# One normalised tile of each group from VectorE to ScalarE, and the sigmoid of a and b one group further back

## What was changed

ScalarE now normalises tile 7 of group n, at the head of its loop step n, with an activation that takes scale and bias per partition; VectorE's operation for it is gone. The sigmoid of a and b at the end of ScalarE's step n is that of group n-3 instead of n-2.

```diff
+            def normalise(v, pairs):
+
+                act.wait_ge(norm_ready, pairs)
+                act.sem_inc(act_gate, 1)
+                at = v % 2 * GT + GT - 1
+                A.activation(x_in[:, v % NX1, GT - 1], x_in[:, v % NX1, GT - 1], ACT.Identity,
+                             scale=norm1[:, v // 2 % 2, 0, at:at + 1], bias=norm1[:, v // 2 % 2, 1, at:at + 1]).then_inc(xn_own, 1)
+
             def body1(r):
                 for u in range(U1):
                     n = r * U1 + u
+                    if valid(n):
+                        normalise(u, r * (U1 // 2) + u // 2 + 1)
                     for half in range(2):
...
-                    m, v = n - 2, (u - 2) % U1
+                    m, v = n - 3, (u - 3) % U1
                     if valid(m):
                         act.wait_ge(prod_ready, m + 1)
-                        rm = chunk_of(r, u, 2)
+                        rm = chunk_of(r, u, 3)
                         act.wait_ge(at_psum, 4 * rm + 4)
...
                     if even:
                         chain(11)
-                    m, v = n - 3, u - 3
-                    if valid(m):
-                        dve.wait_ge(norm_ready, (r * (U1 // 2) + v // 2) + 1)
-                        V.tensor_scalar(x_in[:, v % NX1, GT - 1], x_in[:, v % NX1, GT - 1],
-                                        norm1[:, v // 2 % 2, 0, v % 2 * GT + GT - 1:v % 2 * GT + GT],
-                                        norm1[:, v // 2 % 2, 1, v % 2 * GT + GT - 1:v % 2 * GT + GT],
-                                        ALU.mult, ALU.add).then_inc(xn_own, 1)
                     if even:
                         chain(12)
```

## The computation

```python
x = x + conv(_ln_c(x), ...)            # _ln_c: (v - mean) / sqrt(var + 1e-6) over the channels
# conv:
a = sigmoid((x @ Wa1 + ba1) * (x @ Wa2 + ba2))      # 16 channels
b = sigmoid((x @ Wb1 + bb1) * (x @ Wb2 + bb2))      # 16 channels
g = sigmoid(x @ Wg + bg)                            # 128 channels
z = einsum('bikc,bkjc->bijc', a, b)
return g * (_ln(z, ln2_g, ln2_b) @ Wz + bz)
...
t = t + ffn(_ln_t(t), ...)             # tokens chosen by a softmax over all tokens, 64 experts, top 8
```

## The kernel as it stood

| what | value |
|---|---|
| time, median of 3 runs | 2914.31 us (2913.3 to 2914.92) |
| the profiled execution's own time | 2909.01 us |
| its span | 2907.3 us |
| busy over the span: PE, VectorE, ScalarE, GpSimd | 85%, 86%, 46%, 63% |
| busy from 500 to 700 us (200 us of the first pass): PE, VectorE, ScalarE, GpSimd | 186.02, 187.74, 147.52, 165.95 us |
| DMA share and rate from 500 to 700 us | 0.87, 276 GB/s |
| granted TensorE clock from 500 to 700 us | 1.00 |

### One profiled run, no edit

One profiled execution on the slowest core, in us unless ns is written; L12 is line 12 of the kernel. 1 busy time (PEld: TensorE's weight loads), 2 busy tenths in 40 slices (PEclk: granted clock), 3 DMA queues, 4 the chain that ended last, 5 costly groups with the idle time before them and its releaser, 6 DMA issues. The chain is left out here.

```text
span 2907.3 us, 73777 instructions
## 1 busy us (share of the span) xinstructions
PE 2459.2 (85%) x16595; PEld 2059.6 (71%) x16595; DVE 2511.9 (86%) x9891; ACT 1338.0 (46%) x3008; POOL 1836.7 (63%) x2714
## 2 busy tenths in 40 slices
PE   5999999999999977888888888888888888877716
PEld 4888888888888865776767766666767777666514
DVE  6999999999999952999899998899999999999950
ACT  3877777777777751333333333333333333333300
POOL 5988888888888854665566655555556656555420
PEclk9999999999999988999999999999999999899957
DMA  5988888888888854887778877778878878799806
GB/s 169 286 278 279 275 276 276 274 279 277 274 280 278 276 205 132 292 291 264 271 272 271 283 269 253 256 262 275 276 262 282 283 267 283 253 328 335 301 25 236
DMA packets 276382, 763.57 MB, mean 263 GB/s; under 512 B 45594, under 2 KB 78812, under 8 KB 275932
## 3 DMA queue, kind: packets, MB, share of 16 engines
q1 hardware_dynamic: 246988, 740.20, 75.8%
q10 hardware_dynamic: 28560, 19.35, 2.3%
q0 software_dynamic: 512, 0.53, 0.1%
HBM read 472.00 MB, written 287.97 MB: 261 GB/s over the span
## 5 line engine op out<-in xcount | busy, mean ns | idle before, releaser
L523 POOL TENSOR_SCALAR arena<-arena 128x128 f32<-128x128 f32 x1792 | 859.7, 493 | 198.1 <-DVE arena L826 198.1
L1307 PE MATMUL psum<-w_all,arena 128*128 128x192 f32 x4096 | 910.2, 328 | 0.1
L589 POOL TENSOR_TENSOR arena<-arena 128x512 f32<-128x512 f32 x256 | 326.1, 1274 | 614.3 <-DVE arena L997 405.9
L721 ACT ACTIVATE arena<-psum 128x1024 f32<-128x1024 f32 x256 | 262.0, 1023 | 856.2 <-PE psum L1378 846.5
L1307 PEld LDWEIGHTS psum<-w_all,arena 128*128 128x128 f32 x4096 | 627.8, 194 | 39.2 <-ACT arena L670 0.4
L1304 PE MATMUL psum<-ident,arena 128*128 128x128 f32 x2048 | 566.8, 277 | 80.3 <-ACT arena L670 57.7
L1032 DVE BATCH_NORM_STATS2 arena<-arena 128x6 f32<-128x128 f32 x2048 | 504.4, 282 | 31.8 <-POOL arena L591 27.6
L853 DVE BATCH_NORM_STATS2 arena<-arena 128x6 f32<-128x128 f32 x2048 | 506.5, 279 | 0.4 <-issue 0.3
L1378 PE MATMUL psum<-w_exp,arena 128*128 128x64 f32 x4096 | 501.1, 277 | 0.0
L1378 PEld LDWEIGHTS psum<-w_exp,arena 128*128 128x128 f32 x4096 | 495.0, 198 | 0.0
L1304 PEld LDWEIGHTS psum<-ident,arena 128*128 128x128 f32 x2048 | 288.6, 141 | 132.3 <-issue 122.0
(11 more groups left out here) (186 smaller groups left out, 3273.9 us busy)
## 6 DMA issues: line engine op xcount, KB each, us to landing
arena<-in_x_dram SPq DMA_DIRECT2D x512, 512.0 KB, 5.0
gate_dram<-arena SPq DMA_DIRECT2D x256, 512.0 KB, 5.3
arena<-gate_dram SPq DMA_DIRECT2D x256, 512.0 KB, 5.8
out_dram<-arena SPq DMA_DIRECT2D x256, 512.0 KB, 3.2
arena<-aT_dram SPq DMA_DIRECT2D x128, 256.0 KB, 5.3
aT_dram<-arena SPq DMA_DIRECT2D x64, 256.0 KB, 2.6
b_flat<-in_L_ffn_weight_dram ACTq DMA_DIRECT2D x64, 256.0 KB, 5.5
b_flat<-in_L_ffn_weight_dram SPq DMA_DIRECT2D x32, 512.0 KB, 11.0
```

The costliest lines, as they stand in the source:

```text
L523: norm = G.tensor_scalar(x_in[:, s, t], x_in[:, s, t], norm1[:, par, 0, i + t:i + t + 1], norm1[:, par, 1, i + t:i + t + 1], ALU.mult, ALU ...
L589: G.tensor_tensor(yg[:, s, 0:HT], yg[:, s, 0:HT], xg[:, s, 0:HT], ALU.add)
L1307: pr = PE.matmul(psum[:, 2 + 2 * half + t // 2, at:at + 4 * C + CZ], xT1[:, half, t * P:(t + 1) * P], w_all[:, :], start=True, stop=True)
```

## A guess before measuring

The cycle through TensorE's second half and ScalarE's tile was to bound the first pass: 3.31 us, sigmoid 0.3 to 0.4, tile 0.3, likeliest 3.97 to 3.98 us a group. Gaining 0.07 us times 256, 18 us, gave 2896 us, range 2874 to 2918.

## Measured

Slower: a run takes 4.1% more time than it did.

| | before | after |
|---|---|---|
| time, median | 2913.81 us (2911.93 to 2914.92, 4 runs) | 3031.77 us (3029.9 to 3041.2, 4 runs) |
| the profiled execution's own time | 2909.01 us | 3029.9 us |
| its span | 2907.3 us | 3028.2 us |
| groups of the first pass from 300 to 900 us | 148 | 131 |

The changed kernel is slower by 118 us, a ratio of 1.0412 with a 95% interval of 1.039 to 1.0434. In the first pass a group takes 600 / 131 = 4.58 us in place of 4.05 us.

What follows compares the result with a forecast made beforehand.

Steps and rivals of the forecast that it cites:

- about 0.3 us of a group's idle time: ScalarE, first pass: its idle 1.03 us a group exceeds the new tile, about 0.3 us by half the sigmoid's 417 ns.
- The cycle: First pass: TensorE's second half needs ScalarE's tile, queued behind work needing the previous group's second half; 3.9 to 4.05 us.
- 3.31 us to the end of ScalarE's copy: Cycle term: from the second half's first transpose at 606.73 to the end of ScalarE's copy at 610.04.
- 0.3 to 0.4 us for the sigmoid: Cycle term: the sigmoid on ScalarE adds 0.3 to 0.4 us to the 3.31 us.
- 0.3 us for the tile: Cycle term: the tile on ScalarE adds 0.3 us.
- the forecast gain of 18 us: First pass: 0.07 us a group times 256 groups gained, giving 2896 us.
- VectorE's saving: VectorE, first pass: 0.1 to 0.3 us a group saved without the tile, leaving 3.75 to 3.95 us.
- The strongest way to the other side: Hand-over delays lengthen the cycle and VectorE's product waits for the later sigmoid: 4.10 us a group, about 2927 us.

## Looking back

### Why the prediction was wrong

The prediction was 2896 us, between 2874 and 2918 us; measured were 3031.77 us.

**The main cause is the length of ScalarE's loop, a cost that the prediction put at nothing.** It charged the tile on ScalarE with about 0.3 us of a group's idle time and had no term for the instructions added. They made the body of ScalarE's first-pass loop 340 instructions long, from 300. Since then ScalarE stood still 3 to 4.4 us at each of its 13 jumps back to the head of the loop, 50.9 us in all, where it had stood 0.2 us, and 65 more packets came through an instruction queue, 5 a jump. That it waited for code and not for data is seen in the trace: its next instruction, a register operation, came 3.79 to 5.14 us after each branch, in place of 0.24 to 0.28 us, with one packet of that queue beginning 1.5 to 1.6 us before it each time. With the same operations in a loop of half the length (174 instructions) the changed kernel took 2957.64 us: 74 of the 118 us are the long loop. The kernel before, with nothing moved but its loop filled up to 340 instructions, lost 50 us, and with the same filling in a loop of 174 instructions took 2910.51 us, as before.

**A pause of 4 us costs more than 4 us here.** From turn to turn 16 groups took 72.5 us with the long loop and 67.3 us with the short one, 5.2 us for a pause of 3.96 us. TensorE stood for 4.50 us, and in the 10.5 us after it the granted clock was 0.76, and 0.50 in the first 4.3 us; there its steps took 0.85 us in place of 0.435 us, so that step of ScalarE took 5.82 us (602.03 to 607.85) in place of 4.12 us. The levels are 2.4 GHz for the undisturbed steps and 1.2 GHz for those of double length.

**The cycle was found, and sized too short.** The prediction said that TensorE's second half, ScalarE's work behind it and the tile form a cycle of 3.9 to 4.05 us (its terms add up to 3.91 to 4.01 us), and put the pace at 3.97 to 3.98 us. The trace after shows this cycle with 4.12 us. The terms: 3.31 us to the end of ScalarE's copy were 3.34 us (612.57 to 615.91); 0.3 to 0.4 us for the sigmoid were 0.18 us beyond that, as it overlaps the copy; 0.3 us for the tile were 0.50 us and 0.10 us until TensorE started. So the mis-sized term is the tile, 0.60 us with its hand-over against 0.3 us: it was estimated from half of the sigmoid's time and came out longer than the whole sigmoid (502 against 428 ns). With 0.15 us more in the cycle the forecast gain of 18 us turns into a loss: with the short loop the kernel is 44 us slower than before, a pace of 67.3 / 16 = 4.21 us against 4.05 us. Of these 0.16 us, 0.07 us are the cycle and 0.09 us the longer group once in 16, which comes right after a jump of VectorE's own loop of some 524 instructions.

**VectorE's saving did not show, because the cycle set the pace.** The prediction took 0.1 to 0.3 us a group off VectorE and had the cycle bound the gain; that order held. With the tile moved to between ScalarE's halves, in the changed kernel with its long loop shifted, some groups followed in 3.61 us just after a pause, and the time fell by 25 us, from 3028.96 to 3003.74 us; later in the turn ScalarE's copy waited for VectorE's product, at 4.2 to 4.3 us a group. What limits that pace stays open.

**The strongest way to the other side was half right.** It named longer hand-overs in the cycle and the product waiting for the sigmoid, at 4.10 us a group and 2927 us. The pace of 4.12 us matches it in size, but not in cause: the hand-over from the tile to TensorE measured 0.10 us, and the longer tile, 0.50 us against 0.3 us, made the most of it. VectorE's waits of up to 5.9 us for the one product buffer are also there, but as a consequence of ScalarE's pauses: with the short loop the longest ahead of the product from 300 to 900 us is 0.7 us.

**What stays open** is what sets the limit between 300 and 340 instructions; no length in between was run. Two places of the long loop, 100 instructions apart, both waited, so a mere shift of that size is no remedy. The Trainium skill, page "Runtime: NRT & Kernel Launch", section "Instruction fetch mechanics", says that an engine's instruction memory is filled ahead in sequence, and that a taken branch whose target is outside the current window of two pages stalls for a fetch of the target. The 13 pauses with 5 packets each agree that a jump can wait for code. By that page's figure of 256 instructions a block, an estimate is that of two places 100 instructions apart at least one would hold a body of 340 within two blocks; both runs paused, so the place does not decide as that estimate has it.

### What to carry to other kernels

An operation added to an engine's loop can have a price in code besides its time, here 74 us: compare the instructions of the loop body before and after, and the packets of the instruction queues, before explaining a new wait by data. A wait that comes exactly once a turn, ahead of the first operation of the body, points to the jump, whatever releaser the profile names; counting the increments the operation needs tells it from a dependence, and so does the time from the branch to the engine's next instruction in the trace. The same gap can be hidden: VectorE's loop of 547 instructions had 2.8 to 3.1 us at each jump already before the change. Whether a shorter loop there gains anything was not run. And before moving work to an engine with idle time, close the loop through its queue: ScalarE had 1.03 us a group idle, but the tile stood behind work that waited for the tile before.

### What the runs showed of the hardware

- From the branch at the end of a loop to the engine's next instruction passed 3.79 to 5.21 us with a body of 340 instructions on ScalarE, also where the added 40 were idle increments, and 2.77 to 3.07 us with 547 on VectorE in the kernel before; with 138 on GpSimd, 174 and 300 on ScalarE and 240 on SyncE it was 0.24 to 0.32 us.
- The body of 340 instructions on ScalarE drew 65 or 66 more packets through the instruction queue over 13 jumps than that of 300, and one or two of them began 1.3 to 2.4 us before the next instruction at each jump; in ScalarE's gaps with bodies of 300 and 174 there were none.
- After TensorE had stood 4.50 us, its steps took 0.85 us in place of 0.435 us, at a granted clock of 0.50 (1.2 GHz) in place of 1.00 (2.4 GHz).
- An in-place activation of 128x128 with scale and bias per partition takes 502 ns on ScalarE (482 to 522 ns over 256 of them), against 428 ns for the sigmoid of 128x256 in the same kernel.
